# Two attention layers with quantised FFNs: outputs before the third step, power between GpSimd's passes, an earlier second scale, a split last group and 60 unread products

### What is the reference?

```python
x = x + L0_xattn(layernorm(x), ctx, q_w, q_b, kv_w, kv_b, proj_w, proj_b)   # 16 heads of 16
x = x + L0_ffn(layernorm(x), w_gate, w_up, w_down)                         # 256 -> 704 -> 256
x = x + L1_xattn(layernorm(x), ctx, mask, Wq, Wkv)                         # masked rows of queries
x = x + L1_ffn(layernorm(x), ternary_weight, bias, act_scale)              # int8 input, ternary weight
# x: 16 x 256 x 256, ctx: 16 x 256 x 192, f32
# attention: softmax(q k^T / 4) v in each head; L0 has biases and a projection, L1 has neither
# fp4_linear(x, w): both quantised in blocks of 16 to +-{0, .5, 1, 1.5, 2, 3, 4, 6} * max|block| / 6
# L0_ffn: fp4_linear(silu(fp4_linear(x, gate)) * fp4_linear(x, up), down)
```

### What was edited?

In layer 1 the last group of four pairs (12 to 15) becomes two groups of two, transposed at steps 15 and 18 instead of together at step 17. The tables that replace the formula for the steps leave all other steps as they were. VectorE makes the second weight's scale before the maxima of pair 4 instead of after those of pair 5, divides batch 0's attention outputs before it makes the third weight's step, and converts the ternary weight and the activation scale between pairs 7 and 8 of layer 1 instead of after pair 15. GpSimd's power for batch 0 of the first FFN comes between its two rounding passes instead of after them. TensorE gets 40 unread products between pairs 5 and 6 and 20 between pairs 9 and 10 of layer 0.

```diff
-GROUP = (4, 4)
+GROUPS = (((0, 4), (4, 4), (8, 4), (12, 4)),
+          ((0, 4), (4, 4), (8, 4), (12, 2), (14, 2)))
...
-LAG = (7, 7)
+TURNED_AT = ({5: (0,), 9: (1,), 13: (2,), 17: (3,)},
+             {9: (1,), 13: (2,), 15: (3,), 18: (4,)})
...
@@ TensorE
-                if (n - 1) % GROUP[l] == 0 and GROUP[l] < n <= B * NP + 1:
-                    p = n - 1 - GROUP[l]
-                    max_t(l, p // NP, p % NP // GROUP[l])
+                for f in TURNED_AT[l].get(n, ()):
+                    max_t(l, f)
...
             attend(0, 5)
+            keep_busy(40)
             attend(0, 6)
             tokens("v11", ctxT[1], w_kv1, (CK, CK), C)
             keep_busy(16)
             attend(0, 7, 16)
-            for n in range(8, 12):
-                attend(0, n)
+            attend(0, 8)
+            attend(0, 9)
+            keep_busy(20)
+            attend(0, 10)
+            attend(0, 11)
...
@@ GpSimd
-            def weight_grid(n):
+            def weight_grid(n, meanwhile=lambda: None):
...
+                meanwhile()
                 for i in range(PIECES):
                     pool.wait_ge(sem("w_rounded"), n * PIECES + i + 1)
...
-            weight_grid(2)
-            inverse_deviation("F", 0)
+            weight_grid(2, lambda: inverse_deviation("F", 0))
             weight_products(2)
...
@@ VectorE
             weight_amax(1, "up")
+            weight_scale(1)
             maxima(0, 4)
             parts_lo("k", 1, 1)
             maxima(0, 5)
-            weight_scale(1)
...
             for n in range(11, 16):
                 maxima(0, n)
+            outputs(0, 0)
             weight_step(2)
...
-            outputs(0, 0)
             add_projection(0)
...
             late_query_lo(1)
-            for n in range(6, 16):
+            for n in range(6, 8):
                 maxima(1, n)
             dve.wait_ge(sem("loaded_t"), 16)
...
+            for n in range(8, 16):
+                maxima(1, n)
             outputs(1, 0)
```

More of the change, by code:

```diff
@@ L51 @@
 O_BANK = 7
-GROUP = (4, 4)
+GROUPS = (((0, 4), (4, 4), (8, 4), (12, 4)),
+          ((0, 4), (4, 4), (8, 4), (12, 2), (14, 2)))
 STEP_AT = (1.8, 4.2)
 STEP_EXP = math.log(2.0) / (STEP_AT[1] - STEP_AT[0])
-LAG = (7, 7)
+SHIFTED_AT = ({7: (0,), 8: (1,), 9: (2,), 10: (3,), 11: (4,), 12: (5,), 13: (6,), 14: (7,), 15: (8,), 16: (9,), 17: (10,),
[3 rows of a table added]
+TURNED_AT = ({5: (0,), 9: (1,), 13: (2,), 17: (3,)},
+             {9: (1,), 13: (2,), 15: (3,), 18: (4,)})
+VALUES_AT = ({10: (0,), 12: (1,), 14: (2,), 16: (3,), 18: (4,), 20: (5,), 22: (6,), 24: (7,)},
+             {10: (0,), 12: (1,), 14: (2,), 16: (3,), 18: (4,), 20: (5,), 22: (6,), 24: (7,)})
 PIECES = 4
@@ L156, in two_layers @@
         negmax = [per_batch(f"negmax{l}", [P, T, 2, NP]) for l in (0, 1)]
-        m_parts = [per_batch(f"m_parts{l}", [P, NP // GROUP[l], T, 2, 2, GROUP[l]], F16) for l in (0, 1)]
-        m_T = [per_batch(f"m_T{l}", [4 * GROUP[l], NP // GROUP[l], N], F16) for l in (0, 1)]
+        m_parts = [[sb(f"m_parts{l}{f}", [P, T, 2, 2, size], F16) for f, (_, size) in enumerate(GROUPS[l])]
+                   for l in (0, 1)]
+        m_T = [sb(f"m_T{l}", [4 * max(size for _, size in GROUPS[l]), len(GROUPS[l]), N], F16) for l in (0, 1)]
         probs = sb("probs", [P, 8, T * N])
@@ L203, in wait_read, with group_of @@
             eng.wait_ge(sem(f"bank_read{at(name) % SHARED}"), at(name) // SHARED + 1)
+        def group_of(l, n):
+            f = max(f for f, (first, size) in enumerate(GROUPS[l]) if first <= n)
+            return f, n - GROUPS[l][f][0]
         rounds = [(l, b) for l in (0, 1) for b in batches]
@@ L295, in scores, with scores_t @@
                             filled(last, name)
-            def scores_t(l, b, p, busy=0):
+            def scores_t(l, n, busy=0):
+                b, p = n // NP, n % NP
+                f, h = group_of(l, n)
                 names = [f"T{l}{b}{2 * p + j}" for j in range(2)]
@@ L302, in scores_t @@
                 keep_busy(busy, bank_of(names[0]))
-                if p % GROUP[l] == 0:
-                    pe.wait_ge(sem(f"m_stack{l}{b}{p // GROUP[l]}"), 32)
+                if h == 0:
+                    pe.wait_ge(sem(f"m_stack{l}{f}"), 32)
                     pe.wait_ge(sem(f"ones_set{b}"), 1)
@@ L338, in attend, with max_t @@
                     scores(l, n // NP, n % NP)
-                if (n - 1) % GROUP[l] == 0 and GROUP[l] < n <= B * NP + 1:
-                    p = n - 1 - GROUP[l]
-                    max_t(l, p // NP, p % NP // GROUP[l])
[L342 to L351, removed]
+                for f in TURNED_AT[l].get(n, ()):
+                    max_t(l, f)
+                for m in SHIFTED_AT[l].get(n, ()):
+                    scores_t(l, m, busy)
+                for g in VALUES_AT[l].get(n, ()):
+                    values(l, g // 4, g % 4)
+            def max_t(l, f):
+                pe.wait_ge(sem(f"m_parts_ready{l}"), f + 1)
+                transpose16(f"M{l}{f}", [m_parts[l][f][:, t].rearrange("p j c h -> p (j c h)") for t in range(T)],
+                            4 * GROUPS[l][f][1])
             def o_rows(l, b, busy=0):
@@ L564, in _ @@
             late_query(1)
-            max_t(1, 0, 0)
+            max_t(1, 0)
             late_query_features(1)
@@ L573, in _ @@
             attend(1, 9, 12)
-            for n in range(10, 11 + LAG[1]):
+            for n in range(10, 18):
                 attend(1, n)
             o_rows(1, 0)
-            for n in range(11 + LAG[1], 18 + LAG[1]):
+            for n in range(18, 25):
                 attend(1, n)
@@ L629, in fill_late, with load_max @@
                                  parts["q"][1][:, slot % 2, j, t * P:(t + 1) * P]).then_inc(sem("q1_stack1"), 16)
-            def load_max(l, b, f):
-                wait_read(sp, f"M{l}{b}{f}")
-                g = GROUP[l]
+            def load_max(l, f):
+                wait_read(sp, f"M{l}{f}")
+                first, g = GROUPS[l][f]
+                b, p = first // NP, first % NP
                 for j in range(2):
                     row = j * HROW + SROW
-                    sp.dma_start(stack["q"][b][row:row + 2, f * g:(f + 1) * g, :],
-                                 m_T[l][b][j * 2 * g:(j + 1) * 2 * g, f, :]).then_inc(sem(f"m_stack{l}{b}{f}"), 16)
+                    sp.dma_start(stack["q"][b][row:row + 2, p:p + g, :],
+                                 m_T[l][j * 2 * g:(j + 1) * 2 * g, f, :]).then_inc(sem(f"m_stack{l}{f}"), 16)
             def store(t, b):
@@ L657, in _ @@
             fill_stack("q", 0, 1)
-            load_max(0, 0, 0)
+            load_max(0, 0)
             sp.wait_ge(sem("down_padded"), 1)
@@ L668, in _ @@
                     load(f"m{b}", m_in[b][:, :], mask[b].rearrange("(t p) -> p t", p=P))
-            load_max(0, 0, 1)
-            for f in range(2):
-                load_max(0, 1, f)
+            for f in range(1, 4):
+                load_max(0, f)
             for w, b in (("k", 0), ("k", 1), ("q", 0)):
@@ L679, in _ @@
             fill_late(0, 1)
-            load_max(1, 0, 0)
+            load_max(1, 0)
             wait_read(sp, "q111")
             fill_late(1, 1)
-            load_max(1, 0, 1)
-            for f in range(NP // GROUP[1]):
-                load_max(1, 1, f)
+            for f in range(1, 5):
+                load_max(1, f)
             for b in batches:
@@ L794, in attend @@
             def attend(l, n):
[L796 to L800, removed]
+                for f in TURNED_AT[l].get(n, ()):
+                    copy_max(l, f)
+                for m in SHIFTED_AT[l].get(n, ()):
                     exp(l, m // NP, m % NP)
-                if m >= 5 and m % 4 == 1:
-                    u = (m - 5) // 4
-                    copy_o(l, u // 2, u % 2)
+                for g in VALUES_AT[l].get(n, ()):
+                    if g % 2 == 1:
+                        copy_o(l, g // 4, g % 4 // 2)
             def weight_abs(n):
@@ L827, in copy_o, with copy_max @@
                                      ).then_inc(sem("o_bank_read"), 1)
-            def copy_max(l, b, f):
-                copy(f"M{l}{b}{f}", m_T[l][b][:, f, :], bank_of(f"M{l}{b}{f}").bitcast(F16)[0:4 * GROUP[l], 0:N])
+            def copy_max(l, f):
+                rows = 4 * GROUPS[l][f][1]
+                copy(f"M{l}{f}", m_T[l][0:rows, f, :], bank_of(f"M{l}{f}").bitcast(F16)[0:rows, 0:N])
             def magnitudes(cols):
@@ L950, in _ @@
             late_query(1)
-            copy_max(1, 0, 0)
+            copy_max(1, 0)
             late_query_hi(1)
             late_query_fill(1, (0, 2))
-            for n in range(GROUP[1] + 2, 18 + LAG[1]):
+            for n in range(6, 25):
                 attend(1, n)
@@ L1180, in maxima, with max_parts @@
                                                  ALU.max, negate=True), name)
[L1181 to L1187, removed]
+                f, h = group_of(l, n)
+                if split and h == GROUPS[l][f][1] - 1:
```

(11 more changed lines are left out.)

### Where does the old version spend its time?

One profiled execution on the slowest core, in us unless ns is written; L12 is line 12 of the kernel. 1 busy time (PEld: TensorE's weight loads), 2 busy tenths in 40 slices (PEclk: granted clock), 3 DMA queues, 4 the chain that ended last, 5 costly groups with the idle time before them and its releaser, 6 DMA issues.

```text
span 174.6 us, 3408 instructions; the slowest of 8 cores (170.6 to 174.6 us)
## 1 busy us (share of the span) xinstructions
PE 140.8 (81%) x1236; PEld 96.2 (55%) x1236; DVE 128.3 (73%) x272; ACT 80.2 (46%) x154; POOL 61.4 (35%) x86
## 2 busy tenths in 40 slices
PE   5698999792599679989898889997998787885512
PEld 5587766471244336676766567786676544342300
DVE  2273777998997964792998897486969589676593
ACT  2013456216959876922443322523202278778300
POOL 8150345959899979900060031304010000001010
PEclk9969999999569999999999999999999999999955
DMA  3897489167000021110000000006002200000011
GB/s 70 200 248 132 100 189 222 19 134 247 2 2 4 4 62 34 45 49 0 0 0 0 0 6 0 0 7 83 4 0 54 44 2 4 4 2 0 6 60 60
DMA packets 14195, 9.14 MB, mean 52 GB/s; under 512 B 3745, under 2 KB 13729, under 8 KB 14178
## 3 DMA queue, kind: packets, MB, share of 16 engines
q1 hardware_dynamic: 11168, 6.76, 17.2%
q10 hardware_dynamic: 3010, 2.17, 5.5%
HBM read 5.18 MB, written 0.52 MB: 33 GB/s over the span
## 4 chain that ended last, share of the span: by engine, by line
PE 28%; issue 21%; DVE 16%; DMA 11%; POOL 11%; ACT 9%; SPq 2%; DVEq 0%; POOLq 0%; ACTq 0%
PE banks L269 7%; ACT probs L792 5%; DVE negmax L1178 5%; PE banks L464 4%; PE banks L235 4%; DMA q_stack<-m_T 4%; DMA ctxT<-in_ctx 4%; DMA w_kv<-in_L_xattn_Wkv 3%; POOL wf L997 2%; POOL w_grid L1001 2%; POOL w_quantized L1010 2%; POOL wf L983 2%; PE banks L328 2%; PE banks L291 2%; PE banks L309 2%
## 5 line engine op out<-in xcount | busy, mean ns | idle before, releaser
L1178 DVE TENSOR_REDUCE negmax<-banks 128x2 f32<-128x512 f32 x64 | 40.5, 685 | 9.1 <-PE banks L291 9.1
L792 ACT ACTIVATE probs<-banks 128x512 f32<-128x512 f32 x64 | 34.1, 603 | 11.8 <-PE banks L309 11.7
L464 PE MATMUL banks<-ident 128*128 128x128 f16 x336 | 25.0, 236 | 2.1 <-POOL ident L1039 2.0
L464 PEld LDWEIGHTS banks<-ident 128*128 128x128 f16 x336 | 22.4, 106 | 5.3 <-issue 2.6
L269 PE MATMUL banks<-w_gu,f_qT 128*128 128x352 f32 x64 | 20.1, 462 | 0.7 <-ACT f_qT L700 0.7
L328 PE MATMUL banks<-probs,v_aug 128*32 128x256 f32 x256 | 18.0, 400 | 2.0 <-ACT oT L825 1.0
L291 PE MATMUL banks<-k_stack,q_stack 48*128 48x256 f16 x128 | 12.8, 281 | 8.2 <-ACT probs L792 5.0
L269 PEld LDWEIGHTS banks<-w_gu,f_qT 128*128 128x128 f32 x64 | 11.8, 190 | 6.8 <-ACT f_qT L700 1.2
L309 PE MATMUL banks<-q_stack,k_stack 50*128 50x256 f16 x128 | 12.4, 281 | 3.1 <-DMA q_stack<-m_T 1.8
L1022 POOL TENSOR_TENSOR hq<-h_grid,h_scale 128x704 f32<-128x704 f16 x4 | 5.6, 1410 | 25.6 <-DVE h_grid L76 25.6
L966 POOL TENSOR_TENSOR rstd_L<-var_eps_L,minus_half 128x2 f32<-128x2 f32 x2 | 1.4, 696 | 36.5 <-DVE var_eps_L L1099 36.5
(11 more groups left out here) (131 smaller groups left out, 235.2 us busy)
## 6 DMA issues: line engine op xcount, KB each, us to landing
k_stack<-k_parts SPq DMA_DIRECT2D x24, 64.0 KB, 2.7
q_stack<-q_parts SPq DMA_DIRECT2D x14, 64.0 KB, 3.6
nat_gate<-in_L_ffn_w_down SPq DMA_DIRECT2D x1, 704.0 KB, 5.9
nat_gate<-in_L_ffn_w_gate SPq DMA_DIRECT2D x1, 640.0 KB, 5.8
nat_up<-in_L_ffn_w_up ACTq DMA_DIRECT2D x1, 640.0 KB, 6.8
xr<-in_x SPq DMA_DIRECT2D x2, 256.0 KB, 6.8
out<-y SPq DMA_DIRECT2D x4, 128.0 KB, 1.8
ctxT<-in_ctx SPq DMA_DIRECT2D x2, 192.0 KB, 5.3
```

Source lines behind the costliest of these rows:

```text
L464: nc.tensor.matmul(dst[:, 0:P], ident16[:, :], ident16[:, :], start=True, stop=True)
L792: read(nc.scalar.activation(probs[:, h % 8, :], bank_of(name), ACT.Exp, scale=SCALE), name)
L1178: read(nc.vector.tensor_reduce(negmax[l][b][:, :, j, p], bank_of(name).rearrange("p (t k) -> p t k", t=T), AX_X, ALU.max, negate=True), name)
```

### What were the times without the change?

| | |
|---|---|
| Time, 3 runs | 176.63 us median (175.46 to 178.23) |
| Profiled execution | 176.4 us, its span 174.6 us (slowest core; the cores span 170.6 to 174.6 us) |
| TensorE matmul | 140.8 us busy, 81% |
| VectorE (DVE) | 128.3 us, 73% |
| ScalarE (ACT) | 80.2 us, 46% |
| GpSimd (POOL) | 61.4 us, 35% |
| Granted TensorE clock, 38 to 52 us | 0.76 (1.00 from 52 to 162 us) |
| VectorE busy, 38 to 52 us | 12.88 of 14 us |

### What did the forecast say?

No single bounding engine but a chain of hand-overs, with VectorE busy 73% and TensorE 81%; 0.5 - 0.5 + 0.3, taken as 0.4 us out of 176.6, gave 176.2 us, range 174.2 to 178.2 us.

### Did it help?

The edit cost 2.5% of the run time.

The kernel after took 180.76 us (median; 180.04 to 183.5) against 177.43 us before on the same chip. The ratio is 1.0254, with a 95% interval of 1.0128 to 1.038; by the medians alone it is 1.019. Mean times and mean core spans from here on leave out executions that took over 1.5% more than the fastest of their kernel, or in which one die ran longer than the other at a lower clock. The metric is the slowest of eight cores, and the eight agree less than before (171.7 to 179.6 us, where it was 170.6 to 174.6 us).

The account below looks back on a forecast made before the run.

Parts of the forecast that it names:

- this mechanism: First quantisation of layer 0's FFN input: VectorE operations run longer beside GpSimd's products, 0.73 us against 0.42 us.
- the term: Same quantisation: three to five VectorE operations lose 0.3 us each beside GpSimd's products, 0.9 to 1.5 us back.
- The gain set against it: Third step moved into VectorE's 4.09 us wait for the projection: the projection can start about 0.5 us sooner.
- its three terms: Whole kernel: early attention 0.5 us gained, outputs ahead of the third step -0.5 us net, last group in two 0.3 us gained.
- a better clock at 44 to 52 us: TensorE around 44 to 52 us: worth at most another few tenths, because VectorE limits there.
- delay the scores behind them: Early attention: 40 unread products, longer than their 1.07 us gap, push the next scores back by about 1.5 us.
- its slower case: Whole kernel: unread products and GpSimd's later passes cost more than the freed waits, about 178.2 us; slower by over 2%: 0.04.
- GpSimd's later passes: GpSimd's grid for the third weight starts some 2.5 us later; its products end near 77 us, beside the first quantisation.
- the early part: Early attention: earlier second scale starts GpSimd's pass about 2.1 us sooner; 0.5 us gained after VectorE's load and unread products.
- The last group in two: Layer 1's last group: ScalarE waited 0.59 us for its first scores; 0.3 us gained despite an extra copy and transposition.

### Why was the prediction wrong?

The forecast was no change (176.2 us, within 174.2 to 178.2 us); measured were 180.76 us against 177.43 us, a ratio of 1.0254 (1.0128 to 1.038). Two costs of like size made the loss: taken away one behind the other, they shortened the mean span of the cores by 1.8 us (the clock) and 1.95 us (GpSimd).

**The first main cause is GpSimd's third weight running beside VectorE's quantisation.** With batch 0's outputs ahead of the third step, GpSimd's products of that weight ran where VectorE quantises the first FFN input, and the stretch from the projection's sum to the first quantised tile grew from 8.37 to 10.33 us on every core. Moving outputs and power alone, on the kernel before, made it 1.4% slower (1.0059 to 1.0226). Putting them back in the changed kernel brought it to 0.9943 of before (0.9878 to 1.0007). Holding GpSimd's products back until the quantisation was over, with VectorE's order untouched, brought the stretch to 8.67 us: running side by side is the cause, not the order. The prediction had this mechanism and its sign, and mis-sized the term: 0.9 to 1.5 us in three to five operations at 0.3 us each, taken from one pair (0.73 against 0.42 us). The two operations of the rounding, which read `mag` and `xn`, lost 0.63 and 0.51 us, and five smaller ones joined, 1.96 us in all. The gain set against it, 0.5 us for the earlier projection, was right: 0.6 us. Its sums leaned the same way: 0.5 us less 0.9 to 1.5 us is about -0.7 us, not -0.5 us, and its three terms as written come to 0.3 us, not 0.4 us.

The Trainium skill, "SBUF — State Buffer", section "SBUF: two separate sides", says that where a VectorE operation has two SBUF inputs and GpSimd's reads SBUF, the one that starts first holds the ports they share for its whole instruction and the other waits. The trace agrees: the operation on `mag` and `xn`, both in SBUF, went from 0.42 to 1.05 us beside GpSimd pieces of about 0.94 us (3.77 us for four), and took 0.42 us again for the second tile, when GpSimd was done.

**The second main cause is TensorE's clock falling later.** The prediction said that a better clock at 44 to 52 us was worth a few tenths at most, and never asked where the clock would be afterwards. Before, it fell to half between 39 and 44 us, where VectorE set the pace and a slow TensorE cost little. With the earlier second scale and the 60 unread products TensorE was busy only 1.7 of the 4 us from 44 to 48 us (core 6), with waits of 0.65 and 1.62 us, and on four of eight cores the clock was at half for 7 to 10 us between 47 and 62 us, where TensorE's own work sets the pace. Those cores took 46.8 to 48.1 us from first scores to the projection's sum, the two that had no fall 44.4 us (45.85 us before). The 60 products didn't make this fall: without them it came on all eight cores, and with them alone, without the earlier scale, on one for long and on two for 3 us. The earlier scale is the likely mover; no run had it alone. With 34 further unread products in just those waits, the clock stayed up to 72 us on all cores, all eight took 44.4 us, and the kernel took 177.17 us, a ratio to before of 0.9894 (0.9845 to 0.9944). On average it took 177.0 us, against 180.5 us with the change as made, 2% less, and level with the 176.7 us of the kernel before.

The Trainium skill, "TensorE: Matmul & The Clock Gate", section "What's actually happening", gives two rates for the array, 1.2 GHz after idling and 2.4 GHz when busy. The trace agrees: in windows of 0.5 us from 28 to 84 us the granted clock is 0.50 or 1.00 on every core, except where it changes within the window, and the same 16 products with the values take 1.93 or 1.07 us.

**Together.** With both removed the kernel took 175.54 us, 0.9778 of before (0.9676 to 0.988). So the rest of the change, with the 34 products, is a gain of about 2%, hidden behind the two (on average 174.1 us against 177.4 us, and the mean span of the cores 170.6 us against 173.0 us). Two of its cores still had the clock at half for 3 us, from 41 us on.

**The 40 products did not delay the scores behind them.** The prediction had them do so by 1.5 us, and counted the products among the two causes of its slower case, 178.2 us; the other, GpSimd's later passes, was right. With them in place (core 1) TensorE was done at 32.6 us and waited another 1.13 us for VectorE. The scale put ahead of pair 4's maxima had widened that wait: without the products it is 3.47 us, where it was 1.34 us before, and then the cores are slower still (a mean span of 178.5 us against 174.4 us; the kernel took 183.67 us, 1.027 of before). Where the clock stayed up, the early part gained about 0.9 us (1.45 us to the projection's sum, less 0.6 us for the outputs), not 0.5 us.

**The slowest core decides, and the prediction read one core.** The mean span of the cores rose by 1.5 us, that of the slowest by 3.8 us (174.9 to 178.7 us), because the fall hits some cores and not others, and can meet one that started late: the profiled slowest core had its first scores 4 us behind the others.

**The last group in two:** ScalarE's wait fell from 0.59 to 0.24 us, about the forecast 0.3 us. No run had it alone. From layer 1's first scores to the last product it took 49.0 to 49.1 us on all cores with the waits filled, and 49.7 to 50.4 us before; but some cores without the split (before with the 60 products) reached 49.1 us too, so its worth stays open, and so does that of the ternary weight's conversion moved forward in layer 1. Open too is why only some cores lose the clock when all run the same program.

### What carries over to other kernels?

Filling one wait on TensorE with unread products can leave a second fall of its clock behind the first: look at what follows until the next full stretch, on all cores, and fill that too. Work moved forward on another engine can shift TensorE's waits to where its own work sets the pace. Before delaying a side engine's work, list the operations of the main chain that it will then run beside, and price them by the engine's whole instruction and not by one earlier pair. Where the slowest core is the metric, an event that strikes some cores costs nearly its full size.

### What did the runs show that was not expected?

- Eight cores with one program differ in when the clock falls, and by how much: with the change, from none to 10 us at half. With the waits filled, a wait of 1.80 us at 73 us (77 us on core 2) was followed by a fall on two of eight cores, and cost them 1.9 and 1.6 us.
- Taking away 60 products that nobody reads made the cores slower, from 174.4 to 178.5 us in the mean.
- GpSimd loses beside VectorE as well: four products take 3.77 us beside the quantisation and 3.22 us behind it.
- VectorE's third step took 0.95 and 0.96 us behind the outputs, with GpSimd idle, instead of 1.54 and 1.37 us on seven of eight cores before, beside GpSimd's additions. It gave nothing back, since VectorE waited there for the projection (3.03 us on cores 2 and 3).
